# One exp table for the first two blocks: the second block's softmax goes ahead of the first block's gelu of h, in a graph attention and mixture of experts layer

## What was changed

Only the four order tables are rewritten: the instructions of a stage, its tiles and its waits stay as they are. In ScalarE's table the second block's score term and softmax (scores.1, softmax.1) now precede the gelu of the first block's h (affine.0). They were behind it. The copy of the first block's transposed probabilities (probT.0) now stands behind scores.1 and two casts of W1. TensorE and VectorE follow: mix.1, scores.1 and project.1 are issued earlier, the latter on VectorE ahead of the first router (logits.0), and norm_stats.3 moves from ahead of gates.0 to behind it, while affine.1 goes ahead of gates.0. The warm transposes go from 86 to 111, with four of them ahead of the first up and two behind it. The tables of the later blocks are reordered as well, in small steps. The diff, cut to the part up to the first experts:

```diff
     "PE": """
-        warm.0 warm.0 warm.0 warm.0 warm.0 warm.0 warm.0 warm.0 warm.0 warm.0 node_scores.0 turn_W.0
-        warm.0 warm.0 warm.0 W_a.0 warm.0 warm.0 mix.0 warm.0 warm.0 scores.0 node_scores.1 gnn_rows.0
...
-        probT.0 warm.0 warm.0 warm.0 warm.0 warm.0 warm.0 project.0 mix.1 scores.1 warm.0 warm.0 warm.0
...
-        warm.0 warm.0 warm.0 warm.0 turn_rows.0 warm.0 warm.0 warm.0 warm.0 warm.0 warm.0 warm.0 warm.0
-        warm.0 warm.0 warm.0 ffn_norm.0 warm.0 warm.0 warm.0 warm.0 warm.0 warm.0 warm.0 warm.0 warm.0
-        warm.0 warm.0 warm.0 warm.0 warm.0 probT.1 warm.0 warm.0 warm.0 warm.0 warm.0 logits.0 up.0.0
-        project.1 up.0.1 down.0.0 up.0.2 gatesT.0 down.0.1 bias_term.0 up.0.3 up.0.4 down.0.2 down.0.3
-        up.0.5 up.0.6 up.0.7 scores.2 ffn_norm.1 down.0.4 down.0.5 logits.1 up.1.0 down.0.6 down.0.7
+        turn_W.0 node_scores.0 warm.0 warm.0 W_a.0 warm.0 warm.0 warm.0 mix.0 warm.0 warm.0 warm.0
+        warm.0 warm.0 warm.0 warm.0 warm.0 warm.0 warm.0 warm.0 warm.0 node_scores.1 scores.0 gnn_rows.0
+        mix.1 warm.0 warm.0 warm.0 warm.0 warm.0 scores.1 warm.0 warm.0 warm.0 warm.0 probT.0 warm.0
...
+        warm.0 warm.0 project.0 warm.0 warm.0 warm.0 warm.0 warm.0 warm.0 warm.0 warm.0 warm.0 warm.0
+        warm.0 warm.0 warm.0 probT.1 turn_rows.0 warm.0 warm.0 warm.0 warm.0 warm.0 warm.0 warm.0 warm.0
+        warm.0 warm.0 warm.0 warm.0 warm.0 warm.0 warm.0 warm.0 project.1 warm.0 warm.0 warm.0 warm.0
+        warm.0 warm.0 warm.0 warm.0 warm.0 warm.0 warm.0 ffn_norm.0 warm.0 warm.0 warm.0 warm.0 warm.0
+        warm.0 warm.0 warm.0 warm.0 warm.0 logits.0 warm.0 warm.0 warm.0 warm.0 up.0.0 warm.0 warm.0
+        up.0.1 down.0.0 up.0.2 up.0.3 gatesT.0 up.0.4 bias_term.0 up.0.5 down.0.1 down.0.2 up.0.6
+        down.0.3 up.0.7 scores.2 ffn_norm.1 down.0.4 down.0.5 logits.1 up.1.0 down.0.6 probT.2 down.0.7
...
     "ACT": """
-        node_scores.0 turn_W.0 W_a.0 scores.0 mix.0 softmax.0 split_W1_hi.0 probT.0 node_scores.1
-        gnn_rows.0 split_W1_hi.1 split_W1_hi.2 affine.0 scores.1 split_W1_hi.3 mix.1 turn_rows.0
-        softmax.1 ffn_norm.0 probT.1 up.0.0 up.0.1 up.0.2 gatesT.0 affine.1 up.0.3 up.0.4 up.0.5 up.0.6
+        turn_W.0 node_scores.0 W_a.0 scores.0 mix.0 node_scores.1 softmax.0 split_W1_hi.0 scores.1
+        split_W1_hi.1 probT.0 gnn_rows.0 softmax.1 affine.0 probT.1 mix.1 split_W1_hi.2 turn_rows.0
+        ffn_norm.0 split_W1_hi.3 up.0.0 up.0.1 affine.1 up.0.2 up.0.3 gatesT.0 up.0.4 up.0.5 up.0.6
...
     "DVE": """
-        norm_stats.0 mask.0 node_scores.0 mask.1 scores.0 norm_stats.1 probT.0 split_W1_lo.0 project.0
-        node_scores.1 affine.0 split_W1_lo.1 ffn_stats.0 scores.1 ffn_norm.0 norm_stats.2 probT.1 logits.0
-        norm_stats.3 project.1 gates.0 affine.1 normalise.2 bias_term.0 down.0.0 down.0.1 ffn_stats.1 down.0.2
-        down.0.3 node_scores.2 ffn_norm.1 mask.2 scores.2 down.0.4 normalise.3 down.0.5 down.0.6 norm_stats.4
+        mask.0 norm_stats.0 node_scores.0 norm_stats.1 mask.1 scores.0 node_scores.1 split_W1_lo.0
+        scores.1 probT.0 project.0 probT.1 affine.0 split_W1_lo.1 ffn_stats.0 norm_stats.2 ffn_norm.0
+        project.1 mask.2 logits.0 affine.1 gates.0 normalise.2 norm_stats.3 bias_term.0 down.0.0
+        ffn_stats.1 down.0.1 node_scores.2 down.0.2 ffn_norm.1 down.0.3 scores.2 down.0.4 normalise.3
...
     "POOL": """
-        norm_stats.0 norm_stats.1 project.0 ffn_stats.0 split_W1_lo.2 split_W1_lo.3 ffn_norm.0 logits.0
-        split_b2.0 project.1 norm_stats.2 norm_stats.3 affine.1 normalise.2 ffn_stats.1 ffn_norm.1
+        norm_stats.0 norm_stats.1 project.0 split_b2.0 ffn_stats.0 split_W1_lo.2 project.1 ffn_norm.0
+        logits.0 norm_stats.2 split_W1_lo.3 affine.1 normalise.2 norm_stats.3 ffn_stats.1 ffn_norm.1
```

More of the change, by code:

```diff
@@ L54 @@
-        warm.0 warm.0 warm.0 warm.0 warm.0 probT.1 warm.0 warm.0 warm.0 warm.0 warm.0 logits.0 up.0.0
-        project.1 up.0.1 down.0.0 up.0.2 gatesT.0 down.0.1 bias_term.0 up.0.3 up.0.4 down.0.2 down.0.3
-        up.0.5 up.0.6 up.0.7 scores.2 ffn_norm.1 down.0.4 down.0.5 logits.1 up.1.0 down.0.6 down.0.7
-        probT.2 up.1.1 mix.2 up.1.2 project.2 down.1.0 gatesT.1 down.1.1 bias_term.1 up.1.3 up.1.4
-        up.1.5 scores.3 down.1.2 up.1.6 down.1.3 up.1.7 down.1.4 probT.3 down.1.5 mix.3 ffn_norm.2
@@ L59 @@
[L59 to L63, removed]
@@ L64 @@
-        up.4.4 bias_term.4 up.4.5 up.4.6 down.4.2 down.4.3 down.4.4 up.4.7 down.4.5 down.4.6 down.4.7
+        warm.0 warm.0 project.0 warm.0 warm.0 warm.0 warm.0 warm.0 warm.0 warm.0 warm.0 warm.0 warm.0
+        warm.0 warm.0 warm.0 probT.1 turn_rows.0 warm.0 warm.0 warm.0 warm.0 warm.0 warm.0 warm.0 warm.0
+        warm.0 warm.0 warm.0 warm.0 warm.0 warm.0 warm.0 warm.0 project.1 warm.0 warm.0 warm.0 warm.0
+        warm.0 warm.0 warm.0 warm.0 warm.0 warm.0 warm.0 ffn_norm.0 warm.0 warm.0 warm.0 warm.0 warm.0
@@ new lines @@
+        warm.0 warm.0 warm.0 warm.0 warm.0 logits.0 warm.0 warm.0 warm.0 warm.0 up.0.0 warm.0 warm.0
+        up.0.1 down.0.0 up.0.2 up.0.3 gatesT.0 up.0.4 bias_term.0 up.0.5 down.0.1 down.0.2 up.0.6
+        down.0.3 up.0.7 scores.2 ffn_norm.1 down.0.4 down.0.5 logits.1 up.1.0 down.0.6 probT.2 down.0.7
+        up.1.1 down.1.0 mix.2 up.1.2 project.2 up.1.3 gatesT.1 down.1.1 bias_term.1 up.1.4 up.1.5
+        scores.3 down.1.2 up.1.6 up.1.7 down.1.3 down.1.4 probT.3 down.1.5 mix.3 down.1.6 ffn_norm.2
@@ new lines @@
+        down.1.7 project.3 up.2.0 logits.2 up.2.1 up.2.2 down.2.1 up.2.3 gatesT.2 up.2.4 bias_term.2
+        scores.4 down.2.0 ffn_norm.3 up.2.5 down.2.2 up.2.6 logits.3 down.2.3 down.2.4 probT.4 up.2.7
+        down.2.5 up.3.0 mix.4 down.2.6 gatesT.3 down.2.7 down.3.0 project.4 bias_term.3 up.3.1 up.3.2
+        up.3.3 up.3.4 down.3.1 down.3.2 up.3.5 down.3.3 ffn_norm.4 down.3.4 up.3.6 down.3.5 up.3.7
+        logits.4 down.3.6 up.4.0 down.3.7 up.4.1 up.4.2 up.4.3 gatesT.4 down.4.1 down.4.0 bias_term.4
@@ L65 @@
+        up.4.4 up.4.5 up.4.6 down.4.2 down.4.3 up.4.7 down.4.4 down.4.5 down.4.6 down.4.7
     """,
     "ACT": """
-        node_scores.0 turn_W.0 W_a.0 scores.0 mix.0 softmax.0 split_W1_hi.0 probT.0 node_scores.1
-        gnn_rows.0 split_W1_hi.1 split_W1_hi.2 affine.0 scores.1 split_W1_hi.3 mix.1 turn_rows.0
-        softmax.1 ffn_norm.0 probT.1 up.0.0 up.0.1 up.0.2 gatesT.0 affine.1 up.0.3 up.0.4 up.0.5 up.0.6
-        up.0.7 ffn_norm.1 softmax.2 up.1.0 probT.2 up.1.1 mix.2 gatesT.1 up.1.2 up.1.3 up.1.4 affine.2
@@ new lines @@
+        ffn_norm.0 split_W1_hi.3 up.0.0 up.0.1 affine.1 up.0.2 up.0.3 gatesT.0 up.0.4 up.0.5 up.0.6
+        up.0.7 ffn_norm.1 softmax.2 up.1.0 probT.2 up.1.1 mix.2 up.1.2 up.1.3 gatesT.1 up.1.4 up.1.5
+        affine.2 up.1.6 softmax.3 probT.3 up.1.7 mix.3 ffn_norm.2 up.2.0 up.2.1 affine.3 up.2.2 up.2.3
+        gatesT.2 up.2.4 ffn_norm.3 up.2.5 up.2.6 softmax.4 up.2.7 probT.4 gatesT.3 up.3.0 mix.4 up.3.1
+        up.3.2 up.3.3 affine.4 up.3.4 ffn_norm.4 up.3.5 up.3.6 up.3.7 up.4.0 up.4.1 up.4.2 gatesT.4
@@ L75 @@
+        up.4.3 up.4.4 up.4.5 up.4.6 up.4.7
     """,
     "DVE": """
-        norm_stats.0 mask.0 node_scores.0 mask.1 scores.0 norm_stats.1 probT.0 split_W1_lo.0 project.0
-        node_scores.1 affine.0 split_W1_lo.1 ffn_stats.0 scores.1 ffn_norm.0 norm_stats.2 probT.1 logits.0
-        norm_stats.3 project.1 gates.0 affine.1 normalise.2 bias_term.0 down.0.0 down.0.1 ffn_stats.1 down.0.2
-        down.0.3 node_scores.2 ffn_norm.1 mask.2 scores.2 down.0.4 normalise.3 down.0.5 down.0.6 norm_stats.4
@@ L81 @@
[L81 to L85, removed]
@@ L86 @@
-        down.3.3 down.3.4 down.3.5 down.3.6 logits.4 down.3.7 gates.4 bias_term.4 down.4.0 down.4.1 down.4.2
-        down.4.3 down.4.4 down.4.5 down.4.6 down.4.7
+        mask.0 norm_stats.0 node_scores.0 norm_stats.1 mask.1 scores.0 node_scores.1 split_W1_lo.0
+        scores.1 probT.0 project.0 probT.1 affine.0 split_W1_lo.1 ffn_stats.0 norm_stats.2 ffn_norm.0
+        project.1 mask.2 logits.0 affine.1 gates.0 normalise.2 norm_stats.3 bias_term.0 down.0.0
+        ffn_stats.1 down.0.1 node_scores.2 down.0.2 ffn_norm.1 down.0.3 scores.2 down.0.4 normalise.3
@@ new lines @@
+        down.0.5 mask.3 down.0.6 logits.1 probT.2 norm_stats.4 down.0.7 node_scores.3 gates.1 project.2
+        bias_term.1 down.1.0 affine.2 down.1.1 scores.3 down.1.2 down.1.3 ffn_stats.2 normalise.4
+        down.1.4 ffn_norm.2 probT.3 down.1.5 down.1.6 node_scores.4 down.1.7 project.3 affine.3 logits.2
+        gates.2 ffn_stats.3 bias_term.2 ffn_norm.3 down.2.0 mask.4 down.2.1 down.2.2 scores.4 down.2.3
+        down.2.4 logits.3 down.2.5 gates.3 down.2.6 bias_term.3 probT.4 project.4 down.2.7 affine.4
@@ L88 @@
+        down.3.0 ffn_stats.4 down.3.1 ffn_norm.4 down.3.2 down.3.3 down.3.4 down.3.5 logits.4 down.3.6
+        gates.4 down.3.7 bias_term.4 down.4.0 down.4.1 down.4.2 down.4.3 down.4.4 down.4.5 down.4.6
+        down.4.7
     """,
     "POOL": """
```

(6 more changed lines are left out.)

## The computation

```python
def _L0_gnn_ref(h, adj, W, a, gamma, beta):            # h = layernorm(x)
    Wh = jnp.matmul(h, W)
    s1 = jnp.einsum('bnf,f->bn', Wh, a[:F_out, 0])
    s2 = jnp.einsum('bnf,f->bn', Wh, a[F_out:, 0])
    e = s1[:, :, None] + s2[:, None, :]
    e = jnp.where(e > 0, e, 0.2 * e)
    attention = jax.nn.softmax(jnp.where(adj > 0, e, -9e15), axis=2)
    h_prime = jnp.matmul(attention, Wh)
    hn = layernorm(h_prime) * gamma + beta
    return jax.nn.gelu(hn, approximate=False)

def _L0_ffn_ref(x, gamma, beta, Wr, br, W1, b1, W2, b2):
    xn = layernorm(x) * gamma + beta
    logits = jnp.einsum('bsd,de->bse', xn, Wr) + br
    top_vals, top_idx = jax.lax.top_k(logits, 2)
    w_full = spread(softmax(top_vals), top_idx)         # a gate per node and expert
    for e in range(8):
        h = jax.nn.gelu(jnp.einsum('bsd,dh->bsh', xn, W1[e]) + b1[e], approximate=False)
        y = y + (jnp.einsum('bsh,hd->bsd', h, W2[e]) + b2[e]) * w_full[..., e, None]
    return y

x = x + _L0_gnn_ref(layernorm(x), adj, ...)
x = x + _L0_ffn_ref(x, ...)
```

## The kernel as it stood

| what | value |
|---|---|
| time before, median (lowest to highest) | 148.79 us (148.69 to 149.44) |
| profiled execution: its own time, span of its slowest core | 148.91 us, 147.2 us |
| busy PE, weight loads, DVE, ACT, POOL (share of the span) | 94%, 88%, 69%, 57%, 29% |
| chain that ended last: PE, DVE | 68%, 4% |
| PE busy in tenths, 40 slices of 3.68 us | 5986999399999999999999999999999999999991 |
| granted TensorE clock in tenths, the same slices | 9999999959999999999999999999999999999999 |
| DVE busy in tenths, the same slices | 1257968998999999776898783394974546516643 |
| one cast of a quarter of W1 on ScalarE (at 16.65 us) | 0.60 us |
| DVE busy between 36 and 60 us | 23.17 of 24.00 us |
| PE busy between 60 and 120 us | 60.00 of 60.00 us |

### One profiled run, no edit

One profiled execution on the slowest core, in us unless ns is written; L12 is line 12 of the kernel. 1 busy time (PEld: TensorE's weight loads), 2 busy tenths in 40 slices (PEclk: granted clock), 3 DMA queues, 4 the chain that ended last, 5 costly groups with the idle time before them and its releaser, 6 DMA issues.

```text
span 147.2 us, 3111 instructions; the slowest of 8 cores (145.8 to 147.2 us)
## 1 busy us (share of the span) xinstructions
PE 137.9 (94%) x1009; PEld 129.8 (88%) x1009; DVE 101.4 (69%) x458; ACT 84.3 (57%) x171; POOL 43.2 (29%) x77
## 2 busy tenths in 40 slices
PE   5986999399999999999999999999999999999991
PEld 5765989399999999999889989989989999999991
DVE  1257968998999999776898783394974546516643
ACT  2249998355896387792856884164093164165320
POOL 6304277874353215319330203020241021000000
PEclk9999999959999999999999999999999999999999
DMA  3688980000001000000010000000200000020001
GB/s 91 148 252 192 278 228 2 2 0 4 0 0 38 4 0 0 0 0 4 2 53 0 7 0 0 0 0 4 73 0 0 0 4 0 0 71 0 4 0 56
DMA packets 8920, 5.59 MB, mean 38 GB/s; under 512 B 948, under 2 KB 8392, under 8 KB 8904
## 3 DMA queue, kind: packets, MB, share of 16 engines
q1 hardware_dynamic: 8752, 5.33, 13.6%
q10 hardware_dynamic: 152, 0.07, 0.2%
HBM read 4.34 MB, written 1.05 MB: 37 GB/s over the span
## 4 chain that ended last, share of the span: by engine, by line
PE 68%; DVE 4%; issue 1%; DVEq 0%
PE y_bank L836 34%; PE hid_bank L868 9%; PE hid_bank L869 9%; PE hid_bank L874 9%; PE bank_c L954 2%; DVE acc L608 2%; PE bank_b L966 2%; PE bank_a L978 1%; PE bank_b L878 1%; PE bank_a L878 1%; DVE x_norm L614 1%; DVE mask L679 1%; PE bank_a L992 1%; DVE score L685 0%; PE bank_a L985 0%
## 5 line engine op out<-in xcount | busy, mean ns | idle before, releaser
L480 ACT ACTIVATE hid<-hid_bank,b_sb 128x384 f32<-128x384 f32 (+2 forms) x80 | 45.2, 602 | 33.9 <-PE hid_bank L874 26.8
L836 PE MATMUL y_bank<-W_sb,hid 128*128 128x128 f32 x504 | 61.1, 276 | 0.2 <-DVE acc L608 0.2
L836 PEld LDWEIGHTS y_bank<-W_sb,hid 128*128 128x128 f32 x504 | 59.7, 192 | 1.0 <-issue 0.4
L608 DVE SCALAR_TENSOR_TENSOR acc<-y_bank,gate,acc 128x128 f32<-128x128 f32 x126 | 36.1, 344 | 22.2 <-PE y_bank L836 21.9
L868 PE MATMUL hid_bank<-xn_hi,W_lo 128*128 128x384 f32 (+2 forms) x80 | 30.8, 385 | 0.0
L869 PE MATMUL hid_bank<-xn_hi,W_hi 128*128 128x384 f32 (+2 forms) x80 | 28.4, 356 | 0.0
L874 PE MATMUL hid_bank<-xn_lo,W_hi 128*128 128x384 f32 (+2 forms) x80 | 27.6, 355 | 0.0
L874 PEld LDWEIGHTS hid_bank<-xn_lo,W_hi 128*128 128x128 f32 x80 | 15.5, 195 | 1.5
L868 PEld LDWEIGHTS hid_bank<-xn_hi,W_lo 128*128 128x128 f32 x80 | 15.7, 196 | 1.2
L869 PEld LDWEIGHTS hid_bank<-xn_hi,W_hi 128*128 128x128 f32 x80 | 15.7, 196 | 0.9
L885 PE MATMUL hid_bank<-ident 128*128 128x128 f32 x86 | 12.2, 291 | 1.6 <-POOL ident L348 1.6
(11 more groups left out here) (135 smaller groups left out, 168.3 us busy)
## 6 DMA issues: line engine op xcount, KB each, us to landing
W_sb<-L_ffn_W_dram SPq DMA_DIRECT2D x4, 256.0 KB, 7.5
x_in<-x_dram SPq DMA_DIRECT2D x2, 256.0 KB, 7.5
adj_in<-adj_dram SPq DMA_DIRECT2D x2, 256.0 KB, 6.3
out_dram<-acc SPq DMA_DIRECT2D x2, 256.0 KB, 2.3
x_in<-x_dram SPq DMA_DIRECT2D x2, 192.0 KB, 5.9
adj_in<-adj_dram SPq DMA_DIRECT2D x2, 192.0 KB, 6.0
out_dram<-acc SPq DMA_DIRECT2D x2, 192.0 KB, 2.1
x_in<-x_dram SPq DMA_DIRECT2D x1, 128.0 KB, 3.0
```

The lines of the kernel that those rows point to most:

```text
L480: a.activation(hid[e % NH][:, h, 0:tokens], hid_bank[m % NHB][:, 0:tokens], ACT.Gelu, bias=b1_sb[:, m:m + 1]).then_inc(act[m], 1)
L608: ins = v.scalar_tensor_tensor(acc[q][:, j, :], y[:, j * D:(j + 1) * D], gate[q][:, j, e:e + 1], acc[q][:, j, :], ALU.mult, ALU.add)
L836: ins = t.matmul(y[:, j * D:(j + 1) * D], hid[e % NH][:, h, cols], W2_sb[:, e * HH + h, :], start=(h == 0), stop=(h == HH - 1))
```

## A guess before measuring

TensorE was taken to bound nearly everywhere behind the ramp, VectorE nearly as full from 36 to 60 us; hole and clock gains less 0.5 were summed to 1.3 to 3.4, likeliest 2.5 us: 146.3 us, range 144.2 to 148.8.

## Timing with the edit

Change in run time: +0.78%.

The changed kernel is slower: 1.0078 times the time before, with a 95% interval of 1.0048 to 1.0109. At 148.79 us before that is 1.2 us, or about 149.9 us; its profiled execution took 149.8 us. The median over all its executions (160.99 us) also holds executions in which the cores of a die ran at a lower clock; the ratio leaves them out.

What follows compares the result with a forecast made beforehand.

Steps and rivals of the forecast that it cites:

- the rival: Whole kernel: later h delays first router over 1 us, idle moves to bias_term.0, clock still falls; near 149.9 us, slower chance 0.11.
- hole and clock: Behind the first up products: 1.8 to 2.0 us from TensorE's idle 2.25 us, 0 to 1.4 from the low clock.
- the 0.5: Up to 60 us: about 0.5 us lost since VectorE is full there and must keep pace.
- The gates came less soon than priced: First gates: 3.06 us of VectorE work leaves, 0.87 enters, about 0.2 off for a later router; ready 2.0 us sooner.
- The ramp was sized wrong: Ramp: later gelu and freed ffn_norm.0 cancel, leaving the first up product within 0.5 us of where it was.
- Its reason for a later start: Ramp: probT.0 behind scores.1 (0.97 us) and a W1 cast (0.60 us) moves everything to y_norm back about 1.5 us.
- xn_hi no longer waited for softmax and load: Ramp: ffn_norm.0 no longer waits on ScalarE behind table load and softmax.1, which took 2.47 us.
- a wait or two: Reordered later blocks: added waits, named only within the slower case ending near 149.9 us; no size of their own.

## Looking back

### Why the prediction was wrong: two steps of the sum, and one that it left to the rival

The forecast was 146.3 us with a range up to 148.8, a gain of 2.5 us. The kernel took about 149.9 us, 0.8% more than before.

**The main cause.** The new order of the later blocks costs 1.7 us, which the forecast's sum did not have, and the ramp gives up 1.8 us where the forecast had it keep its place within 0.5. The stretch behind the ramp, from which the whole gain was to come, returned 2.7 us. With the changed tables kept only up to about 55 us, and the old ones behind, the kernel took 0.9951 of the time before (0.9927 to 0.9975). With only the later part changed it took 1.0146 (1.0088 to 1.0204). From the scores of the fourth block to the last matmuls the old order took 89.3 us and the new one 91.0, whichever tables stood in front. On the median core the front part won next to nothing: its ramp lost 2.5 us and the stretch behind returned 2.3.

**The step whose total came out, with its parts missed: hole and clock.** The forecast gave 1.8 to 2.0 us to the idle TensorE at the first gates, 0 to 1.4 to the clock, and took off 0.5. It also added them up wrongly: together they give 1.3 to 2.9 us, and not 3.4, as the 0.5 was taken off the lower end alone. From the first up product to the fourth block's scores TensorE took 29.02 us instead of 31.76, 2.74 less. The hole at the gates closed by 1.28 us (2.25 to 0.97) and not by 1.8 to 2.0. All its idle time in this stretch fell from 2.45 us (2.25 and 0.20) to 1.48 (0.97 and 0.51). The granted clock between 30 and 36 us rose from 0.77 to 1.00. What that was worth is read from the other cores before: all eight idled the same 2.25 us, the clock then fell on three, and these took 31.76 us for the stretch; the five at 1.00 took 31.26 to 31.28. So the clock gave 0.5 us. On those five TensorE had idled another 0.69 us for the first sums of the experts, behind four x_norm of VectorE that a GpSimd addition stretched (1.80 us, 1.11 after), and after the change they idled 0.5 us there. The project of the second block, 0.6 us of TensorE's work, also left this stretch for the ramp, and that moves time and saves none. That the total lies inside what was forecast for this step is in part luck.

**The gates came less soon than priced.** The forecast took 3.06 us of VectorE's work out of the way of the gates, put 0.87 in, and so had them 2.2 us nearer to the router. From VectorE's logits to the last gate_parts took 5.96 us before and 5.59 after: 0.37 less. The missing 1.8 us went into two small instructions, top_w (0.16 to 1.30 us) and picked (0.26 to 1.03), which grew by 1.9 us together, each beside an instruction of GpSimd that reads SBUF and each ending with it. With GpSimd's splits replaced by memsets they took 0.16 and 0.26 us, the gates came 4.51 us behind the logits, and the kernel was 0.9% faster than with the splits. In those 4.51 us one cast still took 0.99 us instead of 0.17 beside GpSimd's addition; without it 3.7 us would be left (an estimate), near the 3.8 that the forecast's terms give. So the forecast's count of what stands ahead of the gates was right, and the stretching was missing. Durations were taken from the rows of before, where these instructions had no such neighbour; new neighbours were not asked for, though that trace held one long meeting (the four x_norm at 1.80 us). This is what the Trainium skill states (SBUF — State Buffer, "Who interferes with whom"): VectorE and GpSimd share a pair of ports, and a VectorE instruction with two SBUF inputs, or in a 2-port mode, waits for the whole of a GpSimd instruction that reads SBUF and came first. By that rule, these traces agree: 1.30 us beside the subtraction, 0.16 us beside the memset, which only writes.

**The ramp was sized wrong.** The forecast had the first up product within 0.5 us of its old place. Its reason for a later start was right and a little short: the copy of the first block's probabilities came 1.75 us later (13.64 instead of 11.89), not 1.5. The product came at 24.26 us instead of 22.42, and on the median core at 24.25 instead of 21.76. On the slowest core 1.84 us is made up of four parts:
- The gelu of h started 2.03 us later (17.48 instead of 15.45), not 1.5. Its input, h_affine, began 1.75 us late and took 0.89 us instead of 0.61, beside GpSimd's split of b2. An earlier input would have won 0.1 us at most: the second block's exp and the table load now stand ahead of it and end at 17.35 us.
- From there to y_norm took 0.78 us longer: the first addition took 1.26 us instead of 0.42 beside GpSimd's b_parts, which the change had moved there. With it moved back the addition took 0.42 us, but the kernel was at 1.0142 (1.0098 to 1.0186), since GpSimd's next split and addition then met four x_norm (2.78 us instead of 1.11).
- xn_hi no longer waited for softmax and load: 1.38 us back (y_norm to xn_hi 1.18 us instead of 2.56). The forecast had counted on 2.47.
- From xn_hi to the up product took 0.41 us longer; the step from the router's matmuls to it is 0.86 us instead of 0.44, and four warm transposes now stand in it.

**The later blocks were not looked at.** They were a wait or two in the sentence for the slower side, and nothing in the sum. In the changed tables GpSimd's products for the last block precede its next step, and they met the third block's y_norm, which took 2.48 us instead of 1.10. TensorE then idled 0.70 and 0.28 us, and the third router came 1.46 us later behind the fourth block's scores; another 0.24 us was lost at the third gates and behind. With these products put back behind, y_norm took 1.11 us and the router came only 0.09 us later than before, so the meeting is what makes it late. But the kernel was at 1.0115 (1.0071 to 1.0159) and not faster. TensorE then idled 0.95 us for the third gates and 0.55 us for the next y_norm. In that kernel the new order has the fourth block's h_affine (1.14 us) ahead of the third gates; h_affine waited 0.93 us for GpSimd, which had the products to do first; GpSimd's addition met top_den (1.25 us instead of 0.17), as it does in the full change (1.23); and the sum over the products (0.95 us) stood ahead of the fourth block's norm. With the addition held back a little it met the following cast instead (1.23 us), and the idle time stayed at 0.92 us. So the cost of the later order is shown as a whole, and so is that the y_norm meeting makes the first wait. How much would be left with that meeting gone and nothing put in its place stays open, and so does how the later wait splits between the late place of the gates, the wait for GpSimd and the meeting at top_den or the cast: no kernel had one without the others.

### What to carry to other kernels

An order table shared by VectorE and GpSimd is priced by neighbours as well as by durations: for each VectorE instruction that reads twice from SBUF, or copies or scales within SBUF, ask which GpSimd instruction will stand beside it in the new order. When all that changes is order, compare the sums of busy time: 458 instructions that took 101.4 us and then 106.1 say that some were stretched, and where to look. They do not say what it costs: with the front part alone changed the sum was 103.6 us and the kernel was faster than before. When a low clock is priced, look at a core of the same run whose clock held. A long change of order should be cut at a point where both kernels have done the same work; the halves here were -0.5% and +1.5%, and the faster half was worth keeping.

### What the runs showed of the hardware that was not expected

- Small instructions lose the most for their size. top_w reads 128x2 and takes 0.16 us alone and 1.30 us beside a subtraction of 128x512 (1.28 us); the loss is near what is left of the neighbour and not a share of the own size.
- The same program and the same idle time do not give the same clock on every core. Before, TensorE idled 2.24 to 2.26 us at the first gates on all eight cores, and the granted clock fell on three. The low clock cost 0.5 us there, where it took the place of a wait of 0.69 us that the other cores had. In the kernel with the split of b2 put back it fell on four cores and cost 1.4 us, with no such wait to hide behind.
- Not every GpSimd instruction does it. Its memset of 128x512 (0.52 us) left a VectorE instruction with two SBUF inputs at 0.16 us. Nor did its powers of 128x4: in the kernel before two of them ran from 27.09 to 29.07 us, and top_w (0.16 us) and picked (0.26 us) went by beside them. They read SBUF too, so "for the whole instruction", as the Trainium skill has it (SBUF — State Buffer, "Who interferes with whom"), is not what this trace shows for them, and the measurement decides.
- Not every VectorE instruction suffers. Two of its sums with one input in PSUM took 0.61 us beside x_Wa on GpSimd, as elsewhere (0.60).
- Taking one meeting of VectorE and GpSimd away made another in three of the kernels: an instruction of GpSimd met another VectorE instruction, or the next in the chain (x_norm 2.78 us, the cast 1.23 us in one and 0.99 in another). A meeting can also stand in a kernel and cost nothing that shows: top_den took 1.23 us in the full change, and TensorE did not idle for it.
